# When SyncE loads the second half of the output weights, and which engine stores the low parts of queries and keys

## The diff under test

SyncE loads the second half of wo ahead of its work on the fourth head (u == 3) where it did so ahead of the second (u == 1). The low parts of queries and keys are stored from ScalarE's queue, each one step after its high part was made; GpSimd keeps only the splits of weights in that stage, and waits for the last low part before it writes the masks.

```diff
@@ norm_and_project, gpsimd
-            for n in range(len(STEPS)):
-                pool.wait_ge(lo_done, n + 1)
-                pool.dma_start(home(n, 1), lo[:, n % BUFS, :].bitcast(F32)).then_inc(lo_stored[n % BUFS], 16)
-                if n < KD:
-                    split_w(2 * KD + n)
+            for n in range(2 * KD, 3 * KD):
+                split_w(n)
@@ norm_and_project, scalar
+            def store_lo(n):
+                act.wait_ge(lo_done, n + 1)
+                act.dma_start(home(n, 1), lo[:, n % BUFS, :].bitcast(F32)).then_inc(lo_stored[n % BUFS], 16)
+
             def high_qk(n):
...
                 nc.scalar.activation(hi[:, n % BUFS, :], ps[n % PS][:, :], ACT.Identity, bias=bias[:, m:m + 1]).then_inc(hi_done, 1)
+                if n > 0:
+                    store_lo(n - 1)
...
             for n in range(MT, len(STEPS)):
                 high_qk(n)
+            store_lo(LAST)
@@ attend, gpsimd
         def _(pool):
+            pool.wait_ge(projected.lo_done, projected.all_done)
             pool.memset(mask[:, :], 0.0).then_inc(masked, 1)
@@ attend, sync
             load_wo(0)
             for u in range(HEADS):
-                if u == 1:
+                if u == 3:
                     sp.wait_ge(wo_split, 2)
                     load_wo(1)
```

## The computation

```python
x = x + attn(layernorm(x))      # 16 heads, causal, softmax, then @ Wo + bo
x = x + experts(layernorm(x))   # 32 experts, top 8, silu(gate) * up, down
x = x + scan(layernorm(x))      # chunked state space layer
x = x + lut_ffn(layernorm(x))   # weights looked up in a table of 16 values

def attn(x):
    q, k, v = (einsum('btc,hcd->bhtd', x, W) + b for W, b in ((Wq, bq), (Wk, bk), (Wv, bv)))
    scores = einsum('bhtd,bhsd->bhts', q, k) * D ** -0.5
    probs = softmax(scores + causal)
    y = einsum('bhts,bhsd->bhtd', probs, v)
    return y.transpose(0, 2, 1, 3).reshape(B, T, H * D) @ Wo + bo
```

## The kernel as it stood

| what | value |
|---|---|
| median of 3 runs | 2504.35 us (2496.16 to 2515.22) |
| the profiled execution | 2502.53 us, span 2501.0 us |
| TensorE busy | 2293.1 us (92%) |
| VectorE busy | 1468.3 us (59%) |
| GpSimd busy | 1083.8 us (43%) |
| ScalarE busy | 983.4 us (39%) |

### Its profile

The page is one execution under the profiler, slowest core; times in us unless marked ns, Lnnn a source line. Parts: engine busy times, 40 slices in busy tenths (PEclk is TensorE's granted clock), DMA queues, the critical chain, the costliest instruction groups (busy, mean ns, idle before and its releaser), DMA issues. The chain is left out here.

```text
span 2501.0 us, 45740 instructions
## 1 busy us (share of the span) xinstructions
PE 2293.1 (92%) x12487; PEld 1756.7 (70%) x12488; DVE 1468.3 (59%) x3444; ACT 983.4 (39%) x2232; POOL 1083.8 (43%) x976
## 2 busy tenths in 40 slices
PE   7987999978559999999999499999899998999998
PEld 5863555537349899899899378887766565788886
DVE  6444666645665555555555557998076665655554
ACT  3124666652444444444444332222265553312111
POOL 3118888877025666666667111111176662000000
PEclk9988999999659999999999799999999999999999
DMA  5468999987549999999998624456497841000001
GB/s 180 124 190 319 346 360 349 359 329 284 219 139 228 275 281 270 264 273 272 251 253 145 191 86 168 160 176 206 142 258 182 202 102 39 13 26 26 25 10 68
DMA packets 256541, 487.08 MB, mean 195 GB/s; under 512 B 32369, under 2 KB 149489, under 8 KB 246674
## 3 DMA queue, kind: packets, MB, share of 16 engines
q1 hardware_dynamic: 190418, 267.84, 35.0%
q0 software_dynamic: 62976, 212.42, 30.3%
q10 hardware_dynamic: 3024, 5.29, 0.6%
HBM read 588.77 MB, written 198.66 MB: 315 GB/s over the span
## 5 line engine op out<-in xcount | busy, mean ns | idle before, releaser
L1499 PE MATMUL m_ps_u<-m_ring,m_xT_hi 128*128 x1280 | 371.0, 351 | 0.2 <-DVE m_xT_lo L1611 0.2
L1467 POOL DMA_INDIRECT expert_sum<-x_res,token_of x160 | 257.7, 1611 | 184.0 <-DMA expert_sum<-x_res,token_of 75.5
L1499 PEld LDWEIGHTS m_ps_u<-m_ring,m_xT_hi 128*128 128x128 f32 x1280 | 237.2, 190 | 1.0 <-issue 0.6
L838 ACT ACTIVATE probs<-ps_c 128x512 f32<-128x512 f32 (+3 forms) x384 | 176.5, 491 | 151.5 <-PE ps_c L764 108.8
L1499 PE MATMUL m_ps_u<-m_ring,m_xT_lo 128*128 x640 | 217.4, 340 | 0.0
L1460 POOL DMA_INDIRECT m_xg<-x_rows,token_of x160 | 172.5, 1078 | 100.6 <-issue 92.6
L1946 PE MATMUL s_ps<-s_x_hi,s_w_hi 128*128 128x512 f32 x512 | 200.6, 392 | 3.2 <-POOL s_w_lo L1916 3.2
L1946 PE MATMUL s_ps<-s_x_lo,s_w_hi 128*128 128x512 f32 x512 | 200.0, 391 | 0.0
L1946 PE MATMUL s_ps<-s_x_hi,s_w_lo 128*128 128x512 f32 x512 | 199.8, 390 | 0.0
L1625 DVE SCALAR_TENSOR_TENSOR m_h<-m_silu,m_xg,m_ps_u 128x128 f32<-128x128 f32 x160 | 55.6, 348 | 236.5 <-ACT m_silu L1564 180.7
L2715 DVE TENSOR_TENSOR x_res<-f_ps_o,x_res 128x512 f32<-128x512 f32 x176 | 109.3, 683 | 143.7 <-PE f_ps_o L2608 143.7
(11 more groups left out here) (364 smaller groups left out, 5674.5 us busy)
## 6 DMA issues: line engine op xcount, KB each, us to landing
m_ring<-w_split SPq DMA_DIRECT2D x160, 1536.0 KB
m_ring<-w_split SPq DMA_DIRECT2D x160, 768.0 KB
w_split<-e_gu_parts POOLq DMA_DIRECT2D x32, 1536.0 KB, 7.7
proj<-s_out SPq DMA_DIRECT2D x32, 1024.0 KB, 4.0
e_raw_gu<-w_experts POOLq DMA_DIRECT2D x32, 768.0 KB
w_split<-e_dn_parts POOLq DMA_DIRECT2D x32, 768.0 KB, 7.3
e_raw_dn<-w_experts POOLq DMA_DIRECT2D x32, 512.0 KB
q_st<-q_parts SPq DMA_DIRECT2D x32, 256.0 KB, 7.1
```

What stands on the lines that cost most here:

```text
L838: nc.scalar.activation(probs[a][j % RING][:, :width], ps_c[(j * BATCH + a) % BUFS][:, :width], ACT.Exp, scale=SCALE).then_inc(exp_done, 1)
L1467: pool.indirect_dma_start(acc[j % 2], rows_at(j), y[j % TURNS], None, bounds_check=PADDED - 1, oob_is_err=True, compute_op=ALU.add).then_i ...
L1499: last = nc.tensor.matmul(ps_u[b % 2][:, :W_UP], x[b % 2][:, k, :], ring[:, first + k * GU_ROW:][:, bass.ds(place, W_UP)], start=(n == 0), ...
```

## On the chip

Slower: a run takes 1.3% more time than it did.

The changed kernel takes 2538.95 us, the median of 4 runs (2535.03 to 2539.19), against 2503.86 us before (the median of 4 runs, one more than in the table ahead). The ratio is 1.0132, with a 95% interval of 1.0106 to 1.0157: slower by about 35 us. The profiled execution has a span of 2537.6 us where that of before has 2501.0 us.

A forecast was written before the change was run, and what follows sets the result against it. The prediction took GpSimd's expert turns to set the block's end, so TensorE's gain counted nothing; 2 us for GpSimd's earlier start and 1 us for fewer collisions gave 2504 - 3 = 2501 us, range 2488 to 2513 us.

The forecast's parts named there:

- GpSimd starts 2 us earlier: Projections: low parts stored from ScalarE may land sooner though issued one high part later, so expert loads start 2 us earlier.
- The strongest way to the other side: Late low parts make VectorE wait, head 0 and GpSimd start 5 us late, expert turns lose 5 us more: 2514 us.
- TensorE's hole of 17 us: Attention: TensorE's 16.95 us standstill and SyncE's 24.7 us wait for wo's split go; TensorE gets some 18 us ahead.
- The block ends with GpSimd's last store: Block's end: GpSimd's last expert store lands near 623.5 us, so TensorE's 18 us become idle time before the layer norm.
- GpSimd's expert turns lose 5 us more: Bad case, expert turns in the block: without the lull in the heads' loads they lose 5 us more.
- fewer collisions: Block's end: fewer collisions of transfers, counted as 1 us earlier.

The follow-up runs named there:

- the run with stores head by head: The change, but each low part leaves ScalarE's queue as four stores of one head each (32 rows of 2 KB): 2511.02 us, ratio 1.0041 to the kernel before.
- the late stores and a hole of 22.8 us: The change with only its store part, the second half of wo loaded at the second head again: 2524.4 us, ratio 1.0113.
- Two kernels without any loss: The change with GpSimd storing low parts, each one step late: 2503.09 us; the change with GpSimd storing the high parts: 2500.46 us.

## Afterwards

### Why the prediction was wrong

The prediction was 2501 us with 2488 to 2513 us; measured were 2538.95 us, 35 us above the kernel before, and in a second measurement of the same kernel 2527.97 us, 21 us above. The direction was wrong too: 3 us of gain were forecast.

**The main cause.** Each step of the projections stores 256 KB of high parts and 256 KB of low parts in DRAM, in the layout [4 heads, 32 rows, 2 KB]. Issued from SyncE's or ScalarE's queue (the profile calls these two hardware queues and GpSimd's a software queue), such stores keep about four packets in flight and hardly ever more than six, and the two queues together do no better than one: 102 to 103 GB/s at a busy share of 0.26 to 0.27 of the 16 engines. That is 5.13 us a step, where TensorE needs 4.08 us. With GpSimd's queue storing the low parts, as before, the transfers were not bound in this way (118 to 134 GB/s, seven or more packets in flight for 62% of the time from 60 to 100 us), and TensorE set the pace. So the last low part was computed at 182.9 us instead of 161.4 us, GpSimd, which waits for the last stores to land, began its 32 expert turns at 202.2 us instead of 176.1 us, and as those turns set the end of the block, the expert stage began at 651.4 us instead of 623.6 us: 28 us of the 35 us. In the second measurement it began 26 us later, which covers its 21 us.

What shows it: with the low parts stored by GpSimd again and only the load of wo moved, the kernel took 2500.98 us against 2504.92 us before, which is no difference. With the high parts given to GpSimd instead, and the low parts left on ScalarE's queue just as in the change, it took 2500.46 us against 2506.75 us. With each low part stored from ScalarE as four stores of 32 rows it took 2511.02 us, and TensorE was again busy without a gap from 90 to 150 us; the 6 us that were left go with TensorE's idle time at 30 to 60 us, where four issues held ScalarE for 2 to 4 us. That these issues are the whole of the rest was not tested by itself.

The Trainium skill, in "DMA: Bandwidth & Descriptors", section "Why a DMA increments its semaphore by 16 and not by 1", says that a transfer is spread over the largest number of engines, up to 16, that divides the outermost dimension (of size above one) of both sides, and on the hardware queues over the lowest-numbered ones. By that rule the target's 4 heads give four engines, the same four for both queues, and 32 rows give 16; the busy share of 0.27, the packets in flight and the run with stores head by head all agree with it. The traces don't name an engine; that the four are the same is inferred, from the 103 GB/s that two queues reach together and from their packets in flight, no more than one of them has alone. The Trainium skill, in the section "Issuing engine by pattern" of the same page, calls the hardware queues generally faster; for two streams of this shape at once the measurement decides otherwise.

**Low parts stored from ScalarE are issued one high part later but may land sooner, so that GpSimd starts 2 us earlier.** This is the step that failed: GpSimd started 26 us later. I priced the move by the time of an issue and by lateness, and never asked how many bytes a second the queue carries for this shape. Lateness was the wrong worry: with GpSimd storing each low part one step late, the kernel took 2503.09 us, though VectorE then waited 24 times for a store. And the capacity could be read from before: a packet of 2 KB took a median 84 ns there too, with four of SyncE's in flight most often. ScalarE already waited for a high part's store, as these lines of SyncE and ScalarE before the change show: the first of four stores was issued at 116.0 us and had its buffer free only at 127.5 us.

```profile
115.99 12.70 SPq L311 DMA_DIRECT2D k_parts<-qk_hi  x4
127.47 0.69 ACT L419 ACTIVATE qk_hi<-qk_ps,b_qk_sb 128x512 fp32r<-128x512 f32 x1 [3.35 <-DMA k_parts<-qk_hi]
```

**The strongest way to the other side: the low parts land later, VectorE waits more for their buffers, and GpSimd starts 5 us late.** The right direction and path, mis-sized: GpSimd started 26 us late. I treated the delay as one landing, paid once; but it is a rate, 1.05 us more in each step once the spare time and the buffers are used up.

**SyncE's wait for the split of wo and TensorE's hole of 17 us go, and TensorE gets 18 us ahead.** Right, with 15 us in place of 18: with only the load of wo moved, SyncE loaded its second half at 258 us without waiting, and TensorE's last output product started at 604.0 us instead of 619.1 us.

**The block ends with GpSimd's last store, so what TensorE gains becomes idle time.** Right, and the runs show it from both sides: with the hole gone and the stores left with GpSimd the next stage began at 627.5 us (623.5 us before), and with the late stores and a hole of 22.8 us it began at 649.7 us, against 651.4 us with the late stores and no hole. It is also why the loss came through undiminished: what was saved lay on TensorE's path, and what was lost lay on GpSimd's.

**GpSimd's expert turns lose 5 us more when the transfers of the heads have no lull: counted only on the bad side, and 1 us of gain for fewer collisions in the forecast.** The gain did not show, and the loss is not settled. With only the load of wo moved, GpSimd started at the same time and issued its last store at 620.0 us instead of 616.3 us, 4 us later. But from its first expert load to its last store it took 438.8 and 440.2 us in the two profiled kernels with wo loaded at the second head, and from 439.2 to 444.1 us in the six executions with the load at the fourth.

What stays open is the rest of the first measurement. Its expert stage was 14 us longer than before in the profiled execution; in the second measurement of the same kernel it was 4 us longer, and the total 11 us less. Two kernels without any loss had it 8 us longer than before, so it varies without this change too; why is not known.

### What to carry to other kernels

Before moving a transfer to another queue, read what the queue carries at that shape: bytes per step over the step's time, and the mean busy share of the 16 engines. Here a share that sat flat at about a quarter (0.26 to 0.27) with two queues busy went with both being held to the rate of four engines, and either of two things lifted it: stores whose target had 32 rows and not 4 heads outermost, or one of the two streams on GpSimd's queue. And ask which engine ends last at the block's end before counting a hole in TensorE: a hole of 17 to 23 us was worth nothing here, while GpSimd's later start by 26 us came back as a block end 26 to 28 us later.

### What the runs showed of the hardware that was not expected

- Two hardware queues with stores of [4, 32, 2 KB] together moved 102 to 103 GB/s, in every window of 30 us from 60 to 180 us, with a median of 84 ns for a packet of 2 KB. One such queue beside GpSimd's queue reached 112 to 136 GB/s in the windows from 60 to 150 us, with TensorE setting the pace.
- A queue slowed one that the diff doesn't touch: ScalarE's waits for stores of high parts rose from 2 (5.8 us) to 21 (92 us).
- Four issues of 64 KB in a row held ScalarE for 2.0 to 5.7 us, where one issue of 256 KB took a median 0.53 us.
- GpSimd's stores of the same shape went out as packets of 4096 bytes, 159 ns each in the median, and not of 2048.
